# Graph-attention kernel: four buffers for the f32 one-hots, half of their flips moved, the clamp of the exponent's argument on ScalarE

**Profiler page.** One profiled execution on the slowest core, in us unless ns is written; L12 is line 12 of the kernel. 1 busy time (PEld: TensorE's weight loads), 2 busy tenths in 40 slices (PEclk: granted clock), 3 DMA queues, 4 the chain that ended last, 5 costly groups with the idle time before them and its releaser, 6 DMA issues.

```text
span 2163.7 us, 65797 instructions
## 1 busy us (share of the span) xinstructions
PE 1949.4 (90%) x20917; PEld 1870.4 (86%) x20917; DVE 1872.0 (87%) x5702; ACT 1489.5 (69%) x3684; POOL 1531.0 (71%) x1583
## 2 busy tenths in 40 slices
PE   4758999999999999999999999999999999999996
PEld 4658889999999998999999999989999998899996
DVE  6648888889888988898889998988889888998895
ACT  2336777777777777777777777777777777777774
POOL 1067777777777777777777777777777777777770
PEclk8579999999999999999999999999999999999997
DMA  3443333433333333433334333433433333433331
GB/s 113 138 135 117 114 115 121 122 118 117 118 117 118 117 118 117 119 118 117 118 118 119 117 118 118 118 117 117 118 117 118 117 118 118 119 119 122 121 102 16
DMA packets 156133, 250.93 MB, mean 116 GB/s; under 512 B 51776, under 2 KB 116416, under 8 KB 156096
## 3 DMA queue, kind: packets, MB, share of 16 engines
q1 hardware_dynamic: 105920, 147.62, 22.3%
q0 software_dynamic: 50176, 102.86, 16.5%
HBM read 236.51 MB, written 13.83 MB: 116 GB/s over the span
## 4 chain that ended last, share of the span: by engine, by line
PE 53%; issue 23%; ACT 12%; POOL 6%; DVE 3%; DMA 2%; ACTq 1%; SPq 0%; DVEq 0%; POOLq 0%
PE pag L522 16%; PE pz L499 9%; PE pz L501 9%; PE pz L508 6%; POOL gx L440 5%; ACT mt L712 5%; PE pnd L538 5%; PE pmt L516 3%; ACT zr L650 2%; DMA px<-x_in 2%; PE pch L608 2%; ACT off L662 2%; PE pch L556 1%; ACT rs L659 1%; ACT neg L656 1%
## 5 line engine op out<-in xcount | busy, mean ns | idle before, releaser
L440 POOL DMA_INDIRECT gx<-xl_tab,edg x1568 | 1523.4, 972 | 583.9 <-issue 477.5
L499 PE MATMUL pz<-w_e,ea 128*128 128x128 f32 x3136 | 569.8, 281 | 7.5 <-DMA gx<-xl_tab,edg 7.3
L700 ACT ACTIVATE m<-m 128x1792 f32<-128x1792 bf16 x112 | 393.1, 3510 | 141.6 <-PE pag L522 138.6
L499 PEld LDWEIGHTS pz<-w_e,ea 128*128 128x128 f32 x3136 | 451.6, 192 | 11.9 <-issue 8.1
L501 PE MATMUL pz<-gx,ident 128*128 128x128 f32 x2240 | 435.4, 276 | 0.0
L522 PE MATMUL pag<-msg,m 128*128 128x136 f32 x3136 | 388.1, 282 | 1.8 <-DVE msg L1013 1.8
L522 PEld LDWEIGHTS pag<-msg,m 128*128 128x128 f32 x3136 | 374.6, 191 | 2.2 <-DVE msg L1013 2.1
L839 DVE SCALAR_TENSOR_TENSOR zl<-pz,zr 128x512 f32<-128x512 f32 x336 | 198.7, 592 | 172.2 <-ACT zr L650 172.1
L501 PEld LDWEIGHTS pz<-gx,ident 128*128 128x128 f32 x2240 | 342.4, 193 | 0.0
L508 PE MATMUL pz<-xrw,mt 128*128 128x128 bf16 x4704 | 336.2, 219 | 0.0
L508 PEld LDWEIGHTS pz<-xrw,mt 128*128 128x128 bf16 x4704 | 301.7, 98 | 5.3
(11 more groups left out here) (152 smaller groups left out, 3174.7 us busy)
## 6 DMA issues: line engine op xcount, KB each, us to landing
ea<-ea_t_in SPq DMA_DIRECT2D x112, 896.0 KB, 4.7
gx<-xl_tab,edg POOLq DMA_INDIRECT x1568
xq<-x_in SPq DMA_DIRECT2D x112, 64.0 KB
xw<-x_in SPq DMA_DIRECT2D x112, 64.0 KB
out_rows<-ob SPq DMA_DIRECT2D x112, 64.0 KB
px<-x_in SPq DMA_DIRECT2D x33, 192.0 KB, 2.4
xl_tab<-pf SPq DMA_DIRECT2D x33, 192.0 KB, 1.9
drow<-dst_row_in SPq DMA_DIRECT2D x112, 56.0 KB
```

The costliest lines, as they stand in the source:

```text
L440: pool.indirect_dma_start(out=gx[:, j, c, :], out_offset=None, in_=xl_tab, in_offset=bass.IndirectOffsetOnAxis(ap=edg[:, j, 0, c:c + 1], a ...
L499: pe.matmul(pz[:, q % 2, k], ea[:, (j - 1) % 2, (c0 + k) * P:(c0 + k + 1) * P], w_e[:], start=k == 0, stop=False)
L700: nc.scalar.activation(m32[:, i], m16[:, (j - 1) % UN].rearrange("p n c -> p c n")[:, 0:CH], ACT.Copy).then_inc(a_m32, 1)
```

**Timings so far.**

| what | value |
|---|---|
| median of 3 runs | 2165.68 us (2163.55 to 2165.92) |
| profiled execution, its own time | 2165.58 us |
| its span | 2163.7 us |
| PE, PEld busy | 90%, 86% of the span |
| DVE busy | 87% |
| ACT busy | 69% |
| POOL busy | 71% |
| PE idle before the flips L516, released by ACT mt L712 | 101.2 us in all |
| ACT mt L712, mean of one | 907 ns |
| chain that ended last | PE 53%, issue 23%, ACT 12%, POOL 6%, DVE 3% |

**Reference program.**

```python
h = _layer_norm(x, ln1_w)
xl = (h @ lin_l_w.T + lin_l_b).reshape(n, h_heads, c)
xr = (h @ lin_r_w.T + lin_r_b).reshape(n, h_heads, c)
e = (edge_attr @ lin_edge_w.T).reshape(-1, h_heads, c)
z = jax.nn.leaky_relu(xl[src] + xr[dst] + e, NEG_SLOPE)
logits = jnp.einsum('ehc,hc->eh', z, att)
m = jax.lax.stop_gradient(jax.ops.segment_max(logits, dst, num_segments=n))
num = jnp.exp(logits - m[dst])
den = jax.ops.segment_sum(num, dst, num_segments=n)
alpha = num / den[dst]
msg = xl[src] * alpha[..., None]
attn_out = jax.ops.segment_sum(msg, dst, num_segments=n).reshape(n, d) + attn_bias
x = x + attn_out
h2 = _layer_norm(x, ln2_w)
x = x + jax.nn.relu(h2 @ fc_w.T) @ proj_w.T
# outside: layernorm(x_in + x); the edges come sorted by dst
```

**Modification.**

`m32` gets four buffers and its copy on ScalarE waits no longer for `sums` of an earlier item. The first half of the flips moves on TensorE from behind the last z group to behind the candidates' matmuls (`ch_cand`) and `xm_ps`, and its copy on ScalarE from behind the normalisation to right behind `relu(w, 2)`. The minimum with zero, until now VectorE's, becomes a Relu of the negated argument on ScalarE; both exponentials then take the scale -1, and the first waits for the last product with `att_ps`, which shares its bank.

```diff
-        m32 = sb("m32", [P, 2, CH, P])
+        m32 = sb("m32", [P, UN, CH, P])
...
-                    sums(u)
+                    sums((j - 3) % UN)
...
                 if p:
                     pe.wait_ge(a_xt, done(w, 0))
                     pe.matmul(xm_ps, xqt[:], w_lr[:, D:2 * D], start=True, stop=True).then_inc(pe_xm, 1)
+                    pe.wait_ge(v_m, done(w, 0))
+                    if not (isinstance(w, int) and w < 1):
+                        pe.wait_ge(a_mt, done(w, 1, 2, 2))
+                    flip(j, 0)
                 if a:
                     z_start(w, j, r, 2)
                     z_end(w, j, 2)
...
                 if a:
                     z_start(w, j, r, 3)
                     z_end(w, j, 3)
-                if p:
-                    pe.wait_ge(v_m, done(w, 0))
-                    if not (isinstance(w, int) and w < 1):
-                        pe.wait_ge(a_mt, done(w, 1, 2, 2))
-                    flip(j, 0)
...
                 if a:
                     act.wait_ge(v_m, done(w, 1))
-                    if c:
-                        act.wait_ge(pe_agg, done(w, 3))
-                    nc.scalar.activation(m32[:, i], m16[:, (j - 1) % UN].rearrange("p n c -> p c n")[:, 0:CH], ACT.Copy).then_inc(a_m32, 1)
+                    nc.scalar.activation(m32[:, (j - 1) % UN], m16[:, (j - 1) % UN].rearrange("p n c -> p c n")[:, 0:CH], ACT.Copy).then_inc(a_m32, 1)
                     relu(w, 2)
                 if p:
+                    one_hots(0)
                     act.wait_ge(v_xv, done(w, 0))
                     nc.scalar.activation(xrw[:, n, 0], xv[:], ACT.Copy).then_inc(a_xhi, 1)
...
                 if c:
                     normalise(0, (v_mv, done(w, 3)), done(w, 3), x1[:, u], hn[:], a_hn)
...
                 if p:
-                    one_hots(0)
                     act.wait_ge(v_xres, done(w, 0))
                     nc.scalar.activation(xrw[:, n, 1], xres[:], ACT.Copy).then_inc(a_xmid, 1)
...
                 if b:
-                    act.wait_ge(v_dmin, done(w, 2))
-                    nc.scalar.activation(exp_ps, dmin[:], ACT.Exp).then_inc(a_exp, 1)
+                    act.wait_ge(v_dlt, done(w, 2))
+                    nc.scalar.activation(dmin[:], dlt[:], ACT.Relu, scale=-1.0).then_inc(a_dmin, 1)
+                    act.wait_ge(a_dmin, done(w, 2))
+                    if a:
+                        act.wait_ge(v_att, group(w, 3))
+                    nc.scalar.activation(exp_ps, dmin[:], ACT.Exp, scale=-1.0).then_inc(a_exp, 1)
                     if c:
                         act.wait_ge(pe_agg, done(w, 3))
-                    nc.scalar.activation(msg[:, :, HC], dmin[:], ACT.Exp).then_inc(a_den, 1)
+                    nc.scalar.activation(msg[:, :, HC], dmin[:], ACT.Exp, scale=-1.0).then_inc(a_den, 1)
...
-                if b:
-
-                    dve.wait_ge(v_dlt, done(w, 2))
-                    V.tensor_scalar(dmin[:], dlt[:], 0.0, None, ALU.min).then_inc(v_dmin, 1)
```

More of the change, by code:

```diff
@@ L237, in gnn_kernel @@
         a_hid = sem("a_hid"); a_fac = sem("a_fac"); a_exp = sem("a_exp")
+        a_dmin = sem("a_dmin")
         a_den = sem("a_den")
@@ L246, in gnn_kernel @@
         v_farg = sem("v_farg"); v_mhi = sem("v_mhi"); v_mlo = sem("v_mlo"); v_dlt = sem("v_dlt"); v_dhi = sem("v_dhi")
-        v_dmin = sem("v_dmin"); v_msg = sem("v_msg"); v_den = sem("v_den"); v_rden = sem("v_rden")
+        v_msg = sem("v_msg"); v_den = sem("v_den"); v_rden = sem("v_rden")
         v_attn = sem("v_attn"); v_x1 = sem("v_x1"); v_st = sem("v_st")
@@ L517, in flip, with sums @@
                 ins.then_inc(pe_mt, 1)
-            def sums(u):
+            def sums(s):
                 for k in range(CH):
-                    ins = pe.matmul(aggr, m32[:, u, k], msg[:, k * H:(k + 1) * H].rearrange("p a b -> p (a b)"),
+                    ins = pe.matmul(aggr, m32[:, s, k], msg[:, k * H:(k + 1) * H].rearrange("p a b -> p (a b)"),
                                     start=k == 0, stop=k == CH - 1)
@@ L667, in step, with one_hots @@
                 p, a, b, c, d = (lo <= k < hi for k in range(5))
-                n, i, v, u, y = j % 2, (j - 1) % 2, (j - 2) % 2, (j - 3) % 2, (j - 4) % 2
+                n, v, u, y = j % 2, (j - 2) % 2, (j - 3) % 2, (j - 4) % 2
+                def one_hots(k):
+                    c0, m = HALVES[k]
+                    act.wait_ge(pe_mt, w * 2 + (k + 1))
+                    nc.scalar.activation(mt[:, j, c0 * P:(c0 + m) * P], pmt[:, 0:m * P], ACT.Copy).then_inc(a_mt, 1)
                 if a:
```

**Predicted.** The ring of waits sets the step and would give 0.4 us a step, 45 us over 112 steps; GpSimd's gathers allow less, so 0.3 us a step, 33 us, was expected: 2133 us, range 2120 to 2161.

**After the run.** The kernel now needs 0.66% less time.

The changed kernel takes 2151.38 us (four runs, 2150.39 to 2152.57) against 2165.8 us before: 14.4 us less, ratio 0.9934 with a 95% interval of 0.9917 to 0.9952. The profiled execution has a span of 2148.6 us, against 2163.7 us.

What follows compares the result with a forecast made beforehand.

Steps and rivals of the forecast that it cites:

- the ring of waits of TensorE, ScalarE and VectorE: Loop of sums, ScalarE's m32 copy and third relu, then VectorE through messages and scan to next sums; said to set the step.
- The ring is led by the copy of m32, and the buffers free it: ScalarE's 3.50 us copy after the sums: with four buffers it starts up to 1.26 us earlier and leaves the ring.
- The relu: ScalarE's third relu, then limited by the third z group: starts about 0.5 us earlier than at 1015.29.
- The copy of the first half stands before xres and takes that part back: ScalarE's flips copy, about 1.0 us, delays the copy VectorE's xres needs: xres again near 1016.45, that gain lost.
- The clamp gives 0.21 us and the wait for the shifted maxima 0.22 us, 0.4 us a step in all: On VectorE: clamp leaves, wait for shifted maxima (25.0 us in all) goes; together 45 us over 112 steps.
- GpSimd never pauses and its train is as long as the loop, so the gathers allow less than the ring gives: GpSimd's 1568 issues of 0.972 us with 0.305 us between: 2002 us, 17.9 us a step, as long as the step.
- The long gather of each step is a stall that shrinks with the step, down to 17.5 us a step: On GpSimd one issue in 14 lasts about 1.3 us, most 0.94; its shrinking lets the step fall to about 17.5 us.
- If the stall stays, only 5 us are gained: TensorE soon waits for GpSimd's gathers: only some 5 us gained, 2160 us, the upper end of the range.

**Why the direction was right and the size wrong.**

The main cause of the measured outcome: the change took about 81 us out of the ring of waits of TensorE, ScalarE and VectorE, and only 14.4 us of it reached the end, because the unbroken train of 1568 gathers on GpSimd, 1989.2 of the 2148.6 us, then set the step. With one of each item's 14 gathers left out, the changed kernel fell by a further 70.5 us to 2080.86 us, the kernel before only by 3 us to 2161.76 us; the ring's gain is the difference of these two.

- *The ring is led by the copy of m32, and the buffers free it.* Right. VectorE's waits for ScalarE's relu fell from 172.1 to 134.6 us over the run, and with 13 gathers the four buffers alone took 2084.14 us, 77.6 us less than the kernel before with 13. The relu was forecast to start 0.5 us earlier; in the changed kernel with 13 gathers, where the ring alone sets the step, VectorE's wait for it is 0.51 us a step shorter.
- *The copy of the first half stands before xres and takes that part back.* Half right. The wait came, 34.3 us over the run, but not as a loss of everything: with 13 gathers it took back 0.38 of the 0.51 us, and 0.13 us a step stayed.
- *The clamp gives 0.21 us and the wait for the shifted maxima 0.22 us, 0.4 us a step in all.* Too small in the sum, and not right in its terms. Between the kernel before and the changed kernel with 13 gathers the step fell from 17.84 to 17.11 us, by 0.74 us (means between 400 and 1600 us of the traces). By the moments at which VectorE's operations begin, the clamp gave 0.12 us, as it had overlapped its neighbours by the rest of its 0.21; the shifted maxima came 0.30 us sooner; xres kept the 0.13 us above; and 0.14 us, which the sum lacked, came at the messages. These had begun 0.33 us after the operation ahead of them, behind an exponential that started only after the clamp; now they begin 0.18 us after it, while it is still running. (The remaining 0.05 us are spread over small shifts.) The two places in the traces of the kernel before and of the changed kernel:

```profile
1005.29 0.27 DVE L1006 TENSOR_TENSOR tmpa<-pcy,fac 128x136 f32<-128x136 f32 x1
...
1005.32 0.27 ACT L730 ACTIVATE pdx<-dmin 128x112 f32<-128x112 f32 x1 [2.69 <-DVE dmin L999]
...
1005.62 2.02 DVE L1013 TENSOR_TENSOR msg<-gx,pdx 128x1792 f32<-128x1792 f32 x1
```

```profile
1014.94 0.27 DVE L1005 TENSOR_TENSOR tmpa<-pcy,fac 128x136 f32<-128x136 f32 x1
...
1015.12 2.01 DVE L1012 TENSOR_TENSOR msg<-gx,pdx 128x1792 f32<-128x1792 f32 x1
```

- *GpSimd never pauses and its train is as long as the loop, so the gathers allow less than the ring gives.* Right, and this was what decided. The prediction gave it too little: it was written as a second limit, and the likeliest time was still put on the side where it gives way.
- *The long gather of each step is a stall that shrinks with the step, down to 17.5 us a step.* This is the step that failed. It follows the step only while something else limits. Then what is added adapts: 0.36 us a step in the kernel before, 0.83 us in the changed kernel with 13 gathers, and the train stays unbroken each time though it isn't what limits. Once the train leads, what is added is what VectorE's operations put in its way: 31.3 us over the 1568 gathers, so 17.76 us a step (1989.2 us over 112). The 17.5 us of the forecast would have needed nearly all of it gone, as 14 undisturbed issues with their pauses are 17.49 us. The train got 11.6 us shorter, 0.10 us a step, where the forecast had the step fall by 0.3 us.
- *If the stall stays, only 5 us are gained.* Too little, for it neither stayed nor went: the gathers' time above 0.944 us each fell from 43.2 to 31.3 us. The rest of the difference in span is a first gather 0.9 us earlier and a last stretch, after the last gather, of 45.5 in place of 48.0 us.

What lengthens a gather was found in the traces and tested. A gather whose begin falls into VectorE's leaky product of the last z group or into its one-hot comparison, both with two tensor inputs in SBUF, ends late by what is left of that operation 0.13 us later (for the leaky product 0.160 us left, 0.165 us added; 0.364 and 0.364 before). Gathers that begin within such operations of every length, the short ones of 0.3 us included, account for all but about 0.3 us of the 43.2 us in the kernel before and of the 31.3 us in the changed one. An operation that started within 0.13 us after the gather added nothing in 965 of 967 cases. With one input of the leaky product moved to PSUM, and its duration unchanged, the gathers beside it fell from 1.11 to 0.94 us and the kernel to 2145.67 us. The Trainium skill, "GPSIMD Engine Reference", section "Specifications", says that GpSimd's interfaces to SBUF are shared with VectorE and contended for by VectorE instructions that have two SBUF inputs; the traces agree, with 1442 of 1457 such gathers over the eight traces longer by what was left, and show it for the issue of a gather.

This also tells which part of the change did what. The four buffers alone took 2139.74 us, 11.6 us less than the whole change. Buffers and flips without the clamp's move took 2149.9 us. So the buffers brought 25 us, the flips' move took 10 us of them, and the clamp's move did nothing that can be told from the spread. The traces fit: between 400 and 1600 us the leaky product stretches no gather and the comparison 13 with the buffers alone, against 68 and 50 in the changed kernel. With the flips moved and the clamp left in place the gathers' time above 0.944 us is 30.0 us and the train 1988.3 us; with the buffers alone they are 19.5 and 1977.5 us. So the price of the flips' move is that of the gathers it puts beside these operations. No run shifted the operations by other means with the flips left where they were.

What stays open is why an operation must be under way when the gather begins: the runs show that it must, not the cause.

**What to carry to other kernels.**

Before summing what a shorter ring will give, add up the engine that never pauses: here 1568 issues of 0.944 us and 477.7 us between them are a floor of 1958 us for the train, and a train with no pause may be following, leading, or both within 3 us; leaving one of its pieces out of both kernels tells which, and the difference of the two shortened kernels tells what the rest has gained. The piece of such a train that is longer than its neighbours deserves a look at what the other engines do in that very moment. And of a change in three parts, time the first alone: here the buffers by themselves were faster than the whole.

**What the runs showed of the hardware that was not expected.**

A train of gathers can lock to VectorE: an issue that begins inside an operation with two SBUF inputs is held until it ends, 0.36 us in each step before and, in the changed kernel with 13 gathers, 0.69 us at the comparison and 0.08 to 0.09 us at each of two short operations, so the train takes the step's time and shows no wait at all. A wait of this kind stands in no list of waits; it shows only in the duration of single issues, 1.61 us beside 0.95. Operations of VectorE of the same length with one input in PSUM held nothing up (66 gathers, 0.445 us left, none added). The order decides: operations with two SBUF inputs that began within 0.13 us after the gather did added nothing to 965 of 967 gathers. And one operation with a single tensor input held gathers too, the minimum with zero from SBUF to SBUF, 0.22 us long: in the two kernels with the buffers alone, 42 of the 43 gathers that began at least 0.027 us after it were longer, by 0.04 us in the mean.
